# A two-layer transformer kernel: who normalises and modulates the MLP input, and where the shift of the keys is added

**Profile.** One profiled execution on the slowest core, in us unless ns is written; L12 is line 12 of the kernel. 1 busy time (PEld: TensorE's weight loads), 2 busy tenths in 40 slices (PEclk: granted clock), 3 DMA queues, 4 the chain that ended last, 5 costly groups with the idle time before them and its releaser, 6 DMA issues. The chain is left out here.

```text
span 1567.4 us, 30063 instructions
## 1 busy us (share of the span) xinstructions
PE 1205.5 (77%) x9276; PEld 930.3 (59%) x9276; DVE 966.3 (62%) x2147; ACT 813.4 (52%) x2164; POOL 733.6 (47%) x732
## 2 busy tenths in 40 slices
PE   2268788977778897489889889889947987788436
PEld 0145555655555575389889889889933444444336
DVE  4586686877778753564754484474444577775633
ACT  1156565656657584366666666667622443333101
POOL 2646647383765611256556646556655233211223
PEclk7588898898989898699999999999977999888658
DMA  7500000000000000603000300000043365331135
GB/s 218 162 1 3 1 10 1 10 3 7 2 7 9 1 10 8 236 9 120 12 12 8 123 8 11 10 8 11 10 154 72 83 94 106 61 46 20 22 110 154
DMA packets 152775, 76.43 MB, mean 49 GB/s; under 512 B 99992, under 2 KB 143384, under 8 KB 152408
## 3 DMA queue, kind: packets, MB, share of 16 engines
q1 hardware_dynamic: 144696, 66.42, 16.3%
q0 software_dynamic: 3072, 6.31, 1.2%
q10 hardware_dynamic: 4896, 2.36, 0.5%
HBM read 54.77 MB, written 19.76 MB: 48 GB/s over the span
## 5 line engine op out<-in xcount | busy, mean ns | idle before, releaser
L1454 POOL TENSOR_TENSOR hl<-hid,hh 128x256 fp32r<-128x256 f32 x396 | 292.6, 741 | 224.1 <-ACT hh L1431 220.3
L1497 DVE SCALAR_TENSOR_TENSOR hid<-GU,gub,sg 128x256 f32<-128x256 f32 x396 | 190.3, 481 | 194.4 <-ACT sg L1425 114.7
L1325 PE MATMUL GU<-xh,wh 128*128 128x256 f32 x792 | 233.0, 294 | 42.6 <-DVE wl L1473 33.4
L1425 ACT ACTIVATE sg<-GU,gub 128x256 f32<-128x256 f32 x396 | 188.2, 475 | 121.9 <-PE GU L1327 120.4
L1326 PE MATMUL GU<-xl,wh 128*128 128x256 f32 x792 | 225.1, 284 | 0.0
L1327 PE MATMUL GU<-xh,wl 128*128 128x256 f32 x792 | 224.7, 284 | 0.0
L1325 PEld LDWEIGHTS GU<-xh,wh 128*128 128x128 f32 x792 | 151.6, 191 | 52.9 <-issue 27.8
L1431 ACT CAST hh<-hid 128x256 fp32r<-128x256 f32 x396 | 158.1, 399 | 29.7 <-DVE hid L1497 28.4
L1326 PEld LDWEIGHTS GU<-xl,wh 128*128 128x128 f32 x792 | 151.9, 192 | 0.0
L1327 PEld LDWEIGHTS GU<-xh,wl 128*128 128x128 f32 x792 | 151.9, 192 | 0.0
L628 ACT ACTIVATE prob<-prob,rZ 128x272 f32<-128x272 f32 (+1 forms) x256 | 98.9, 462 | 59.0 <-DVE rZ L1010 58.9
(11 more groups left out here) (305 smaller groups left out, 2880.9 us busy)
## 6 DMA issues: line engine op xcount, KB each, us to landing
raw<-in_expert_w SPq DMA_DIRECT2D x4, 2688.0 KB, 12.3
late<-in_w SPq DMA_DIRECT2D x20, 256.0 KB, 6.3
raw<-in_expert_w SPq DMA_DIRECT2D x4, 1152.0 KB, 6.7
list<-zero SPq DMA_DIRECT2D x4, 1024.0 KB, 8.7
modb<-mod_d SPq DMA_DIRECT2D x9, 384.0 KB, 4.2
early<-rel_d SPq DMA_DIRECT2D x1, 3072.0 KB, 13.1
qkv_d<-qkv SPq DMA_DIRECT2D x48, 64.0 KB
early<-in_w SPq DMA_DIRECT2D x12, 256.0 KB, 4.2
```

The lines of the kernel that those rows point to most:

```text
L1325: pe.matmul(out, lhs[0], rhs[0], start=start, stop=False, skip_group_check=True)
L1425: act.activation(sg[:, c % BUFS], GU[c % BUFS][:, 0:TT], ACT.Silu, bias=gub[:, GATE, e * CH0 + c:e * CH0 + c + 1]).then_inc(silu, 1)
L1454: pool.tensor_tensor(hl[:, b], hid[:, b], hh[:, b].bitcast(F32), ALU.subtract).then_inc(hid_lo, 1)
L1497: dve.scalar_tensor_tensor(out=hid[:, c % BUFS], in0=GU[c % BUFS][:, TT:2 * TT], scalar=gub[:, UP, e * CH0 + c:e * CH0 + c + 1], in1=sg[:, ...
```

**Starting point.**

| what | value |
|---|---|
| time, median of 3 runs (lowest to highest) | 1574.98 us (1562.34 to 1577.71) |
| the profiled execution: its own time, its span | 1569.16 us, 1567.4 us |
| busy in the span: PE, DVE, ACT, POOL | 1205.5, 966.3, 813.4, 733.6 us |
| 300 to 360 us, about one slot: PE, DVE, ACT, POOL busy | 49.16, 47.53, 39.52, 37.88 us |
| granted clock in that stretch, and in 540 to 600 us | 0.94, 1.00 |
| idle of POOL before krs L1127, 100 to 600 us | 76.4 us, 7 times |

**Reference program.**

```python
def _ln(x, g, b, eps=1e-05):
    m = jnp.mean(x, axis=-1, keepdims=True)
    v = jnp.var(x, axis=-1, keepdims=True)
    return (x - m) / jnp.sqrt(v + eps) * g + b
...
kv = kv * cos + _rotate_half(kv) * sin
lkv = _ln(lkv, ln_local_g, ln_local_b)              # windows of 128 keys and the 128 before
lsim = jnp.einsum('bwid,bwjd->bwij', lq, lkv)
pkv = jax.nn.softmax(gkv_seg @ w_proj, axis=-2)     # 16 segments of 16 keys, for each head
gkv = _ln(pooled, ln_global_g, ln_global_b)
gsim = jnp.einsum('bnd,brd->bnr', q, gkv)
v = jnp.concatenate([gkv, lkv], axis=-2)
attn = jax.nn.softmax(masked [gsim, lsim], axis=-1)
out = (attn @ v) @ w_out + b_out
# then: x1 = x + gate * out;  h2 = layernorm(x1) * (1 + scale) + shift
# h2 goes to the router (top 2 of 4 experts) and into the experts' row lists
```

**Patch.** The layernorm of the MLP input is done by ScalarE in two activations with scale `rs2` and bias `-mean * rs2` (`n2`). TensorE transposes `n2`, in step 4 behind the scores, and ScalarE applies `MCB` and `MSB` to the transposed rows, by partition, as it copies them out of PSUM. GpSimd modulates `n2` into `h2` for the lists in step 5. The local shift is no longer added to `V`: it is the bias of ScalarE's copy of the transposed keys, is subtracted from the pooled values (`gs`), and its product with `w_out` is added once to `b_out`, since the probabilities of a row add up to 1. GpSimd weighs the keys ahead of normalising them. ScalarE's `kvraw` copies and scaling of the probabilities stand ahead of its `hkv` and `h2T` copies.

```diff
@@ sync, pooled_values: values from gs instead of gk
-                sp.wait_ge(g_norm, 3 * (b + 1))
+                sp.wait_ge(g_norm, 4 * (b + 1))
...
@@ tensor
-            for m in (MSA, MCA):
+            for m in range(5):
                 mm = pe.transpose(O[:, m * NB:(m + 1) * NB], modr[:, 0, m * D:(m + 1) * D], ident[0:NB, 0:NB])
             mm.then_inc(modT_mm, 1)
             pe.wait_ge(w_in, 16 * n_w)
+            pe.wait_ge(modT_out, 1)
+            for e in range(2):
+                mm = pe.matmul(O[e * DH0:(e + 1) * DH0, NT:NT + P], lng[:, 1, :], ident, start=True, stop=True)
+            mm.then_inc(modT_mm, 1)
+
+            def shift_out():
+
+                pe.wait_ge(modT_out, 2)
+                for hp in range(HP):
+                    mm = pe.matmul(O[:, 0:D], shiftT[:], wout[:, hp, :], start=(hp == 0), stop=(hp == HP - 1))
+                mm.then_inc(modT_mm, 1)
...
             def h2T_mm(slot, b):
-                pe.wait_ge(h2_done, b + 1)
+                pe.wait_ge(n2_done, b + 1)
                 bank, a = use("h2T", slot)
                 for t in range(TILES):
-                    mm = pe.transpose(a[:, t * P:(t + 1) * P], h2[:, t, :], ident)
+                    mm = pe.transpose(a[:, t * P:(t + 1) * P], n2[:, t, :], ident)
...
                     if heads:
                         scores(n, slot, bp, hp)
+                    if late and hp == 4:
+                        h2T_mm(slot, slot - 1)
+                    if norm and hp == 4:
+                        hT_mm(slot, slot + 2)
...
-                    if late and hp == 3:
-                        h2T_mm(slot, slot - 1)
-                    if norm and hp == 3:
-                        hT_mm(slot, slot + 2)
@@ scalar
-                    act.copy(kT[:, np_, 2 * c:2 * c + 2, NSEG:KEYS[1]],
-                             a[:].rearrange("p (u k) -> p u k", u=2)).then_inc(bank.drained, 1)
+                    act.activation(kT[:, np_, 2 * c:2 * c + 2, NSEG:KEYS[1]], a[:].rearrange("p (u k) -> p u k", u=2),
+                                   ACT.Identity, bias=shiftT[:, 0:1]).then_inc(bank.drained, 1)
...
-                        act.copy(h2T[:], A0[:, 0:NT]).then_inc(bank0.drained, 1)
+                        act.activation(h2T[:], A0[:, 0:NT], ACT.Identity, bias=modT[:, MSB, bass.ds(l, 1)],
+                                       scale=modT[:, MCB, bass.ds(l, 1)]).then_inc(bank0.drained, 1)
...
+                    if late and hp == 3:
+                        act.wait_ge(ln2_rstd, 2 * (l + 1))
...
+                        xr = x1[:, bass.ds(l * TILES, TILES), :]
+                        for t in range(TILES):
+                            i = act.activation(n2[:, t, :], xr[:, t, :], ACT.Identity, bias=nm2[:, 1, t:t + 1],
+                                               scale=rs2[:, t:t + 1])
+                        i.then_inc(n2_done, 1)
@@ vector
-            def first_row_shift(bp):
...
-            def mlp_rows(slot, b):
-
-                dve.wait_ge(ln2_rstd, b + 1)
...
-                for t in range(TILES):
-                    i = dve.tensor_scalar(h2[:, t, :], rows(x1, b)[:, t, :], mv2[:, t, 0:1], rs2[:, t:t + 1],
-                                          ALU.subtract, ALU.mult)
-                i.then_inc(r_step, 1)
-                dve.wait_ge(r_step, R_STEPS * b + 6)
-                dve.tensor_tensor(h2[:], h2[:], mods(b, MCB), ALU.mult).then_inc(r_step, 1)
-                dve.wait_ge(r_step, R_STEPS * b + 7)
-                dve.tensor_tensor(h2[:], h2[:], mods(b, MSB), ALU.add).then_inc(h2_done, 1)
...
+                    if isinstance(slot, int) and slot == 0 and hp == 0:
+                        dve.wait_ge(w_in, 16 * n_w)
+                        dve.wait_ge(modT_mm, 3)
+                        dve.tensor_tensor(bout[:], bout[:], O[:, 0:D], ALU.add).then_inc(cast, 1)
@@ gpsimd
-                if not known_zero(b):
-                    for t in range(TILES):
-                        pool.wait_ge(kv_norm, 6 * b + 3 + t)
-                        pool.tensor_tensor(heads_of(V[:, bp, t, :]), heads_of(V[:, bp, t, :]), per_head(lng[:, 1, :]),
-                                           ALU.add).then_inc(kv_norm, 1)
...
+                pool.wait_ge(g_norm, 4 * b + 3)
+                pool.tensor_tensor(gs[:], gk[:], lng[:, 1, None, :].broadcast_to([P, 4, DH0]), ALU.subtract).then_inc(g_norm, 1)
+
+            def modulate(b):
+                pool.wait_ge(n2_done, b + 1)
+                if not known_zero(b):
+                    pool.wait_ge(scat, 64 * b)
+                pool.tensor_tensor(h2[:], n2[:], modb[:, bass.ds(b, 1), MCB * D:(MCB + 1) * D].broadcast_to([P, TILES, D]),
+                                   ALU.mult).then_inc(h2_done, 1)
+                pool.wait_ge(h2_done, 2 * b + 1)
+                pool.tensor_tensor(h2[:], h2[:], modb[:, bass.ds(b, 1), MSB * D:(MSB + 1) * D].broadcast_to([P, TILES, D]),
+                                   ALU.add).then_inc(h2_done, 1)
...
                         pool.tensor_tensor(rs2[:], rs2[:], half[:, 0:TILES], ALU.pow).then_inc(ln2_rstd, 1)
+                        pool.wait_ge(ln2_rstd, 2 * l + 1)
+                        pool.tensor_tensor(nm2[:, 1, :], nm2[:, 0, :], rs2[:], ALU.mult).then_inc(ln2_rstd, 1)
                     if early and hp == 3:
-                        normalise(b, np_)
                         if not known_zero(b):
                             weigh(slot, b)
+                        normalise(b, np_)
...
+                    if late and hp == 5:
+                        modulate(l)
```

More of the change, by code:

```diff
@@ L67 @@
     place(_name, _width)
-T_STEPS, R_STEPS, SEG_STEPS, G_STEPS = 13, 7, 4, 3
+T_STEPS, R_STEPS, SEG_STEPS, G_STEPS = 13, 5, 4, 3
 CONST_W = sum(w for _, w in CONST.values())
@@ L218, in layer0_attention @@
         modb = sb("modb", [P, NB, 6 * D])
-        modT = sb("modT", [P, 2, NB])
+        modT = sb("modT", [P, 5, NB])
         bn = sb("bn", [P, TILES, 6])
@@ L245, in layer0_attention @@
         gk = sb("gk", [P, 4, DH0])
+        gs = sb("gs", [P, 4, DH0])
+        shiftT = sb("shiftT", [P, P])
         gv = sb("gv", [32, 2, HP, P])
@@ L261, in layer0_attention @@
         h2 = sb("h2", [P, TILES, D])
+        n2 = sb("n2", [P, TILES, D])
+        nm2 = sb("nm2", [P, 2, TILES])
         h2T = sb("h2T", [P, NT])
@@ L307, in layer0_attention @@
         z_recip = sem("z_recip"); p_norm = sem("p_norm"); o_mm = sem("o_mm"); aT_out = sem("aT_out")
-        r_step = sem("r_step"); ln2_rstd = sem("ln2_rstd"); h2_done = sem("h2_done")
+        r_step = sem("r_step"); ln2_rstd = sem("ln2_rstd"); n2_done = sem("n2_done"); h2_done = sem("h2_done")
         t_step = sem("t_step"); t_exp = sem("t_exp"); slot_out = sem("slot_out"); kv_rstd = sem("kv_rstd"); g_rstd = sem("g_rstd")
@@ L368, in pooled_values @@
                         sp.dma_start(gv[16 * e:16 * e + 16, bp, 2 * g:2 * g + 2, e * DH0:(e + 1) * DH0],
-                                     gk[32 * g:32 * g + 16].rearrange("s (u e) d -> s u e d", e=2)[:, :, e, :]).then_inc(gv_in, 16)
+                                     gs[32 * g:32 * g + 16].rearrange("s (u e) d -> s u e d", e=2)[:, :, e, :]).then_inc(gv_in, 16)
                 sp.wait_ge(gv_in, 128 * (b + 1))
@@ L443, in gkT_mm @@
             def gkT_mm(slot, b):
-                pe.wait_ge(g_norm, 3 * (b + 1))
+                pe.wait_ge(g_norm, 4 * b + 3)
                 bank, a = use("gkT", slot)
@@ L451, in kT_mm @@
                 if c == 0:
-                    pe.wait_ge(kv_norm, 6 * (b + 1))
+                    pe.wait_ge(kv_norm, 4 * (b + 1))
                 bank, a = use(f"kT{c}", slot)
@@ L506, in av @@
                 pe.wait_ge(pT_out, n + 1)
-                if not known_zero(n):
+                if known_zero(n):
+                    pe.wait_ge(cast, 3)
+                else:
                     pe.wait_ge(aT_out, n)
@@ L561, in slot_program @@
                         pe.wait_ge(set_up, PT_ZERO)
+                        shift_out()
                     if hp < HP - 1 and heads:
@@ L611, in _ @@
             act.wait_ge(modT_mm, 1)
-            act.copy(modT[:].rearrange("p m b -> p (m b)"), O[:, 0:2 * NB]).then_inc(modT_out, 1)
+            act.copy(modT[:].rearrange("p m b -> p (m b)"), O[:, 0:5 * NB]).then_inc(modT_out, 1)
+            act.wait_ge(modT_mm, 2)
+            act.copy(shiftT[:], O[:, NT:NT + P]).then_inc(modT_out, 1)
             def exponentials(n, hp):
@@ L646, in slot_program @@
                     last = heads if hp > 0 else late
+                    if norm and hp in (5, 6):
+                        t = hp - 5
+                        for k, (bank, a) in enumerate(((bank0, A0), (bank1, A1))):
+                            bank.wait_full(act, f"kv{t}{k}", slot)
+                            if k == 0 and not known_zero(r):
+                                act.wait_ge(kv_r, 2 * r + t - 1)
+                            act.copy(kvraw[:, t, k * 512:(k + 1) * 512], a[:]).then_inc(bank.drained, 1)
```

(58 more changed lines are left out.)

**Forecast.** The prediction took TensorE's stops for the MLP input in the first attention as the bound: 29 us net of new waits, 10 for the clock and 3 for the fill make 42 us, so 1533 us, range 1515 to 1550.

**Effect.** Run time went down by 3.1%.

The changed kernel took 1521.98 us as the median of five runs (1513.62 to 1525.59), against 1574.98 us before. The ratio is 0.9686 with a 95% interval of 0.9651 to 0.9722: 3.1% faster, some 49 us by the ratio and 53 us between the medians.

A forecast was written before the change was run, and what follows sets the result against it.

The forecast's parts named there:

- 29 us for the stop less new waits: First attention: TensorE's 46.6 us of stops, less 7 x 2.5 or 17.5 us of new waits, is 29 us.
- That the stop goes: First attention: TensorE's transpose waits for VectorE's last modulating add seven times, 46.6 us in all; the change removes this.
- Why the stop was so long: VectorE's two 128-column normalisations alone took 3.58 us while GpSimd ran; the transpose came after 7.75 us of idling.
- That the transpose stood ahead of the next scores: TensorE's queue: the MLP input's transpose precedes the next scores, leaving other engines nothing to do on the heads.
- The estimate of 2.5 us a slot for new waits: Each of seven slots: 1 us of new waits for GpSimd's chain and 1.5 us for ScalarE's work, 17.5 us in all.
- The clock's share, 10 us: Matmuls behind the stop, at the higher clock, give 1 to 2 us in each of seven slots, 10 us in all.
- The key part for an estimated 3 us: Keeping the shift out of the first values shortens the fill of the first attention by an estimated 3 us.
- GpSimd's load doesn't grow: GpSimd gains two 0.73 us operations, a third for pooled values and a bias product, against two 2.45 us adds lost.
- The way in which it was to end slower: GpSimd's chain becomes every slot's wait, giving back the stop and 3 us more per slot: 1595 us; slower by over 1%, 0.02.

**Why the prediction was right in its time and wrong in what it rests on.**

The prediction was 1533 us (1515 to 1550), 42 us faster; measured were 1521.98 us, 53 us faster. The time lies in the range. The sum behind it gave almost all of the gain to one half of the change, and that step failed. That the number came so near is in part luck: two terms of the sum were off in opposite directions. It took 29 us for the stop less new waits and 10 us for a higher clock; over the whole first attention TensorE's idle time fell by 49 us (3.4 us of it in the fill), and its busy time did not fall at all (463.2 us before, 463.7 us after).

**The main cause of the outcome.** In the first attention TensorE stopped once in a slot for 7.75 us, six times, until VectorE had made the MLP input. Under that stop, from 318.17 to 325.92 us in the slot below, ran the first half of a second chain, GpSimd's work on the next keys: normalising 3.75 us, weighing 3.93 us, then gain 4.84 us and shift 4.88 us.

```profile
317.85 3.75 POOL L1136 TENSOR_TENSOR V<-kvc,krs 128x1024 f32<-128x1024 f32 x2
...
321.57 3.93 POOL L1154 TENSOR_TENSOR wk<-kvr,pk 128x1024 f32<-128x1024 f32 x2
...
325.47 4.84 POOL L1142 TENSOR_TENSOR V<-V,lng 128x1024 f32<-128x1024 f32 x2
...
330.26 4.88 POOL L1147 TENSOR_TENSOR V<-V,lng 128x1024 f32<-128x1024 f32 x2
330.70 1.09 PE L439 MATMUL A<-wk,const 128*32 128x256 f32 x16
```

TensorE needs the results in the steps right behind. The weighed keys were done at 325.50 us and used at 330.70 us, 5.2 us later. With the stop shortened by 7.1 us TensorE would be there before them. So while TensorE stood still for the MLP input, GpSimd caught up, and the trace showed one wait for the weighed keys, in the first slot, and none in the others. The change removes the stop and shortens and reorders this chain too, and only both together give the gain. With the MLP input made the new way alone the kernel took 1553.2 us against 1570.2 us (ratio 0.9909), with the key part alone 1566.64 us (0.9985), with both 1521.98 us against 1574.98 us (0.9686).

**That the stop goes: right.** It was foreseen as 46.6 us in seven waits; it was six of 7.7 us, as the seventh took 0.23 us in a slot with GpSimd idle. In the changed kernel each takes 0.65 us. (The prediction set the score matmuls right behind the stop, 1.94 us, beside faster ones, 1.07 us, two pairs of heads later; they stand one pair later.)

**Why the stop was so long: right in that GpSimd's work beside it stretched it.** VectorE's four operations took 7.4 us in a slot with GpSimd running and 1.45 us in the slot without. When GpSimd was only made to wait for them, the two normalisations fell from 3.58 us to 0.69 us (2 x 0.343), and the stop from 7.75 to 1.8 us. The Trainium skill ("SBUF — State Buffer", section "Who interferes with whom") says that a VectorE instruction with two SBUF inputs contends with a GpSimd instruction that reads SBUF, and that this contention is "an exclusive lock". This trace agrees: VectorE's add of 0.42 us took 1.90 us, about the length of one weighing operation of GpSimd (1.97 us). But the same kernel was no faster (1572.34 us, ratio 1.0032), since TensorE then waited up to 4.8 us for the weighed keys.

**That the transpose stood ahead of the next scores: it mattered little.** With the transposes and ScalarE's copies of them moved one step back and nothing else the kernel took 1568.3 us (0.9983), with a stop of 6.4 us: VectorE's queue was held up, with the reciprocals and maxima of the heads in it.

**The estimate of 2.5 us a slot for new waits: somewhat high, and gone in the net.** It set 1.5 us for ScalarE and 1 us for GpSimd. Measured were 0.65 us for ScalarE's normalisation, 0.74 us for its copy, and some 0.6 us for VectorE in the step after, about 2 us. Other waits grew shorter beside them: in six slots with five of the stops, 38.7 us, the idle time fell by 37.9 us.

**The clock's share, 10 us: it did not come, yet the clock is what makes a wait dear.** TensorE's busy time over six slots fell by 1.9 us only. The matmuls behind the stop did get faster, but in the changed kernel the clock still fell once in each slot, at two shorter waits for ScalarE (2.1 and 1.7 us in four of six), and in six slots some 49 us of matmuls ran at the lower clock, against some 56 us before. With GpSimd's order alone undone it was some 100 us, 6.2 to 8.1 us of it behind each wait of 4.2 us. This kernel was 35.6 us longer in six slots than the full change, and of these 21.6 us were the same matmuls at the lower clock and 14.0 us waiting. The Trainium skill ("TensorE: Matmul & The Clock Gate", section "What's actually happening") says that the clock has two levels only. This trace agrees: short stretches show 0.50 (1.2 GHz) and 1.00 (2.4 GHz), and values between only where a change falls inside the stretch.

**The key part for an estimated 3 us: this is the step that failed.** The prediction said that GpSimd's load doesn't grow, which is right (245.2 us busy in six slots before, 234.4 us after), and concluded that its part of the change was worth only the fill. The fill did give 3.4 us. But inside the slots the key part turns 14 us into 49 us by the ratios: what counted was not how much GpSimd did but when its weighed and pooled keys were ready, once the stop no longer covered them. The two edits in it give most of their gain only together as well: with the MLP input the new way and the weighing first, but the shift left with GpSimd, the ratio was 0.9866, as TensorE then waited 2.8 us for VectorE and 2.7 us for the pooled keys; with the shift out, but the weighing last, it was 0.9912, as it waited 4.2 us for the weighed keys.

**The way in which it was to end slower.** It was that GpSimd becomes the wait of every slot. The mechanism is real, and three kernels with only a part of the change show it; but none of the three was slower than the kernel before, and the full change avoids it.

**Was the move to ScalarE needed?** Not for the most of it. With the key part, VectorE still making the MLP input and GpSimd made to wait for it, the kernel took 1533.17 us (0.9747), 40 of about 49 us; with the shift left on GpSimd it took 1567.44 us (0.9983). That leaves 0.6% for the move, and as the two intervals (0.9705 to 0.9788, 0.9651 to 0.9722) overlap, it is not shown that the move is worth anything by itself.

**What to carry to other kernels.**

A wait in the trace names the chain that came last, not the one that would have come next. Before a wait is priced as a gain, ask for each other engine what it finished during that wait and who needs that next: if another engine's chain starts under a stop of 8 us and is done only 5 us before its result is used, both must be shortened, or the wait only changes its name. When two halves of a change give 1% and nothing alone, they may still give 3% together, so a half that measures as nothing isn't yet worthless. A wait of TensorE costs its own length and the slower matmuls behind it, so where the next wait stands matters as well as how long it is.

**What the hardware showed that was not expected.**

With GpSimd weighing last and the rest as changed, a wait of 4.2 us was followed by 8.1 us at a granted clock of 0.50. The stop of 7.75 us in the kernel before was followed by a shorter slow stretch, as these windows show. Columns: window, length, busy us (instructions) of TensorE's matmuls, its weight loads, VectorE, ScalarE and GpSimd, granted clock, DMA share, GB/s.

```profile
318.00:326.00 8.00, 0.26 (x3) 0.09 (x2) 7.47 (x5) 1.28 (x4) 8.00 (x5) 0.82 0.00 0
326.00:329.00 3.00, 3.00 (x14) 2.14 (x15) 0.00 (x0) 1.78 (x5) 3.00 (x2) 0.50 0.02 5
330.70:338.00 7.30, 7.30 (x55) 4.57 (x55) 3.62 (x7) 5.82 (x18) 5.73 (x4) 1.00 0.00 1
```

Here the clock fell at about 323.1 us, inside the stop, and rose at about 329.6 us, 3.7 us behind its end. The slots agree: 3.7 to 6.1 us of matmuls at the lower clock behind each of five stops of 7.7 us, and 6.2 to 8.1 us behind each of five waits of 4.2 us. In six slots the same matmuls were busy for 331.1 us with the long stops and for 350.7 us with the shorter waits, though not all of that lies right behind them. Why the slow stretch is longer behind the shorter wait was not tested.

The clock also fell behind waits that are shorter still. In the changed kernel TensorE waited 2.11 us at 320.48 us and 1.70 us at 323.70 us, both times for ScalarE, and the clock was at 0.50 from about 323.5 to 337.2 us, with some 11.5 us of matmuls in it. No kernel here removed these two waits.

With the MLP input made the new way, GpSimd weighing first and the shift left with it, VectorE's operation on 4 columns took 1.87 us, from 316.01 to 317.88 us, while GpSimd ran a 1024-column addition that ended at 317.85 us; in the kernel before the same operation took 0.17 us in every slot. In this collision the time lost went by what was left of GpSimd's operation, not by the size of VectorE's own.
